# Forming the attention's probability-value product once per head group instead of once per key half

**Profile.** The page is one execution under the profiler, slowest core; times in us unless marked ns, Lnnn a source line. Parts: engine busy times, 40 slices in busy tenths (PEclk is TensorE's granted clock), DMA queues, the critical chain, the costliest instruction groups (busy, mean ns, idle before and its releaser), DMA issues.

```text
span 1514.4 us, 30006 instructions
## 1 busy us (share of the span) xinstructions
PE 1241.6 (82%) x9486; PEld 839.7 (55%) x9486; DVE 1075.8 (71%) x3012; ACT 990.4 (65%) x1910; POOL 697.4 (46%) x886
## 2 busy tenths in 40 slices
PE   5843265788899899989998999889988998888875
PEld 2422154565666666666666666666665665555543
DVE  4533533468888788887888788878887777777754
ACT  5722121357777777777777777777777777777774
POOL 4412733236544644464446544654455444444321
PEclk9965586799999999999999999999999999999986
DMA  6853565444544445444445444554444444333200
GB/s 208 274 172 119 184 201 174 141 138 150 165 149 145 145 149 152 155 151 148 151 151 158 150 148 149 159 160 148 138 135 143 137 131 128 109 114 99 66 16 15
DMA packets 169174, 216.84 MB, mean 143 GB/s; under 512 B 19002, under 2 KB 157628, under 8 KB 162492
## 3 DMA queue, kind: packets, MB, share of 16 engines
q1 hardware_dynamic: 162876, 198.15, 42.2%
q0 software_dynamic: 6144, 16.79, 3.2%
HBM read 133.33 MB, written 79.43 MB: 140 GB/s over the span
## 4 chain that ended last, share of the span: by engine, by line
PE 42%; DVE 23%; issue 15%; POOL 8%; DMA 6%; ACT 5%; SPq 1%; DVEq 0%; POOLq 0%; ACTq 0%
DVE mx L1154 9%; PE mx_pair L1430 5%; PE bank L1389 4%; PE ex_pair L1373 4%; PE bank L1505 4%; PE bank L1457 3%; DVE small L1210 3%; PE mx_pair L1351 3%; PE bank L1451 3%; PE bank L1401 3%; PE bank L1513 2%; POOL xs_d L733 2%; DVE t L1205 2%; DVE bn L970 2%; PE bank L1471 2%
## 5 line engine op out<-in xcount | busy, mean ns | idle before, releaser
L1154 DVE TENSOR_REDUCE mx<-mx_pair 128x4 f32<-128x1024 f32 x256 | 312.7, 1222 | 45.7 <-PE mx_pair L1430 44.9
L917 ACT ACTIVATE pt<-ex_pair 128x1024 f32<-128x1024 f32 x256 | 262.1, 1024 | 21.0 <-PE ex_pair L1373 20.7
L755 POOL TENSOR_TENSOR hid<-hid,t 128x256 f32<-128x256 f32 x256 | 193.4, 769 | 142.5 <-DVE t L1205 141.3
L1430 PE MATMUL mx_pair<-ks,qs 62*128 62x256 f32 x1024 | 132.1, 334 | 68.8 <-DVE mx L1154 67.2
L1389 PE MATMUL bank<-pt,va 128*32 128x256 f32 x2048 | 168.9, 402 | 3.5 <-ACT pt L917 2.5
L942 ACT ACTIVATE hid<-bank 128x256 f32<-128x256 f32 x256 | 98.5, 385 | 101.5 <-PE bank L1401 100.4
L1430 PEld LDWEIGHTS mx_pair<-ks,qs 62*128 62x128 f32 x1024 | 85.3, 196 | 141.8 <-DVE mx L1154 136.0
L714 POOL TENSOR_TENSOR rs<-ve,mhalf 128x2 f32<-128x2 f32 x96 | 68.6, 714 | 202.2 <-DVE ve L976 183.8
L1505 PE MATMUL bank<-ew,xst 128*128 x480 | 126.0, 408 | 9.3 <-ACT xst L886 7.5
L1373 PE MATMUL ex_pair<-qs,ks 64*128 64x256 f32 x1024 | 131.0, 335 | 1.8 <-ACT pt L917 1.2
L768 POOL TENSOR_TENSOR pl<-pf,ph 128x512 fp32r<-128x512 f32 x32 | 40.8, 1274 | 193.3 <-ACT ph L891 193.1
(11 more groups left out here) (218 smaller groups left out, 2732.0 us busy)
## 6 DMA issues: line engine op xcount, KB each, us to landing
ks<-ksplit_d SPq DMA_DIRECT2D x192, 128.0 KB
qs<-qsplit_d SPq DMA_DIRECT2D x192, 128.0 KB, 3.1
ys_d<-ys SPq DMA_DIRECT2D x56, 256.0 KB, 3.1
xs<-xs_d SPq DMA_DIRECT2D x24, 512.0 KB, 4.4
x<-in_x SPq DMA_DIRECT2D x32, 256.0 KB, 4.0
va<-in_ctxT SPq DMA_DIRECT2D x32, 256.0 KB, 3.7
xl<-in_x SPq DMA_DIRECT2D x32, 256.0 KB
x_d<-xl SPq DMA_DIRECT2D x32, 256.0 KB, 2.9
```

Of the source, the lines that this page charges most:

```text
L755: pool.tensor_tensor(part_, part_, t1[:, c % 2], ALU.mult).then_inc(hid_made, 1)
L917: act.activation(pt[:, slot:slot + 2].rearrange("p i a c -> p (i a c)"), ex_pair[:, :], ACT.Exp).then_inc(ex_made[u % 2], 1)
L1154: dve.tensor_reduce(mx[:, t].rearrange("p (r g j) -> p r g j", r=2, j=2)[:, :, g], mx_pair[:, :].rearrange("p (r j s) -> p r j s", r=2, j= ...
L1430: ins = pe.matmul(shared_bank(job, r)[:, j * S:(j + 1) * S], qs[par][rows, 2 * g + j, t * P:(t + 1) * P], ks[par][rows, 2 * g + j, :], sta ...
```

**Starting point.**

| | before |
|---|---|
| median of three runs | 1517.38 us (1515.87 to 1520.53) |
| profiled execution, its own time | 1516.19 us |
| span of the profiled execution | 1514.4 us |
| TensorE (PE) busy | 1241.6 us, 82% |
| VectorE (DVE) busy | 1075.8 us, 71% |
| ScalarE (ACT) busy | 990.4 us, 65% |
| GpSimd (POOL) busy | 697.4 us, 46% |
| mean granted TensorE clock | 0.924 |
| `pv` products (L1389), 256 units | 168.9 us busy, 3.5 us idle before them |
| exponentials (L917), 256 units | 262.1 us busy, 21.0 us idle before them |

**Task.**

```python
def _L1_xattn_ref(query, key, value, mask, Wq, bq, Wk, bk, Wv, bv, Wo, bo):
    q = _split_heads(query @ Wq.T + bq, B, S)
    k = _split_heads(key @ Wk.T + bk, B, S)
    v = _split_heads(value @ Wv.T + bv, B, S)
    scores = jnp.einsum('bhqd,bhkd->bhqk', q, k) / jnp.sqrt(jnp.float32(D_K))
    m = mask[:, None, :, :]
    scores = jnp.where(m == 0, jnp.float32(NEG), scores)
    p_attn = jax.nn.softmax(scores, axis=-1)
    x = jnp.einsum('bhqk,bhkd->bhqd', p_attn, v)
    x = x.transpose(0, 2, 1, 3).reshape(B, S, H * D_K)
    return x @ Wo.T + bo

x = x + _L0_xattn_ref(_layernorm(x), ctx_1024, ctx_1024, ...)   # autocorrelation attention
x = x + _L0_ffn_ref(_layernorm(x), ...)                          # 8 experts, top 1
x = x + _L1_xattn_ref(_layernorm(x), ctx_1024, ctx_1024, mask_Bx1xS2_ik0, ...)
x = x + _L1_ffn_ref(_layernorm(x), ...)                          # gated, ternary weights, INNER = 1024
```

**Modification.** The eight `pv` units of a batch element become four, one per head group: each waits for both halves' exponentials and does both halves' products in a row. The new unit stands where the second half's unit stood (tick 516 + 26g on TensorE; before, the halves stood at 503 + 26g and 516 + 26g). One semaphore `pv_done` takes the place of two, so the exponential of either half waits until the whole unit of the head group before it is done. Buffers, the products themselves and all other jobs' places stay.

```diff
     "pe": {
...
-        "pv": 10, "route": -8, "sort": -63,
+        "pv": 23, "route": -8, "sort": -63,
...
-    "exp": (8, 12), "pv": (8, 13), "out": (4, 31), "norm": (2, 3), "gate_up": (8, 8), "h_max": (2, 21),
+    "exp": (8, 12), "pv": (4, 26), "out": (4, 31), "norm": (2, 3), "gate_up": (8, 8), "h_max": (2, 21),
...
-        sc_ready, ex_made, pv_done, ot_made = sems("sc_ready", 2), sems("ex_made", 2), sems("pv_done", 2), sem("ot_made")
+        sc_ready, ex_made, pv_done, ot_made = sems("sc_ready", 2), sems("ex_made", 2), sem("pv_done"), sem("ot_made")
...
                     u = c
                     after4(act, sc_ready[u % 2], b, u // 2 + 1)
                     if u >= 2:
-                        after4(act, pv_done[u % 2], b, u // 2)
+                        after4(act, pv_done, b, u // 2)
                     else:
-                        after4(act, pv_done[u % 2], b.ago(1), 4)
+                        after4(act, pv_done, b.ago(1), 4)
...
                     g = c
-                    after4(act, pv_done[1], b, g + 1)
+                    after4(act, pv_done, b, g + 1)
...
-                    after4(dve, pv_done[1], b.ago(2), 4)
+                    after4(dve, pv_done, b.ago(2), 4)
...
                 if job == "pv":
 
-                    u = c
-                    g, key = u // 2, u % 2
-                    after4(pe, ex_made[u % 2], b, u // 2 + 1)
-                    if u == 0:
+                    g = c
+                    for key in range(2):
+                        after4(pe, ex_made[key], b, g + 1)
+                    if g == 0:
                         after(pe, va_made, b)
                         after4(pe, ot_made, b.ago(1), 4)
-                    elif key == 0:
+                    else:
                         after4(pe, ot_made, b, g)
-                    for i in range(4):
-                        r, j = i // 2, i % 2
-                        h = r * H // 2 + 2 * g + j
-                        ins = pe.matmul(obank[32 * i:32 * i + 32, 0:S], va[:, par, key, h * 32:h * 32 + 32],
-                                        pt[:, (2 * u + r) % 4, j], start=(key == 0), stop=(key == 1))
-                    ins.then_inc(pv_done[u % 2], 1)
+                    for key in range(2):
+                        for i in range(4):
+                            r, j = i // 2, i % 2
+                            h = r * H // 2 + 2 * g + j
+                            ins = pe.matmul(obank[32 * i:32 * i + 32, 0:S], va[:, par, key, h * 32:h * 32 + 32],
+                                            pt[:, 2 * key + r, j], start=(key == 0), stop=(key == 1))
+                    ins.then_inc(pv_done, 1)
```

**Predicted.** TensorE and VectorE were taken to bound the steady part in turn; plus and minus 0.57 us cancel, leaving 0.1 us per batch element, 3 us over 32: 1520 us, in effect no change, range 1507 to 1536 us.

**Outcome.** Change in run time: +2.5%.

The kernel after took 1553.61 us (median of nine runs, 1549.56 to 1563.8) against 1517.26 us (ten runs) for the kernel before on the same chip: slower by 2.5%, ratio 1.0253 with an interval of 1.0226 to 1.0279. The forecast was 1520 us, no change.

What follows compares the result with a forecast made beforehand.

Steps and rivals of the forecast that it cites:

- TensorE and VectorE bound the steady part in turn: Most of a batch element: TensorE runs without a gap, VectorE's row maxima close behind; TensorE waits twice, 1.60 and 1.12 us.
- A half's unit holds TensorE for 0.57 us, and joining two saves next to nothing: On TensorE: a half's unit holds it about 0.57 us with no gap between, so joining two saves next to nothing.
- Unit 2, out of a wait and behind it, costs 0.57 us: On TensorE: leaves a stretch ending in the 1.60 us wait, gaining nothing, and joins gapless work beside unit 3: plus 0.57 us.
- Unit 6, out of the stretch before the last row maxima and into a wait, gives back 0.57 us: On TensorE: goes from just ahead of the last row maxima into the 1.12 us wait behind them: minus 0.57 us.
- Unit 4, moved within the gapless stretch, counts as nothing: On TensorE: moves within the stretch without gaps, counted as no change in time.
- The exponentials held by the joined unit are hidden: On ScalarE: exponentials of units 4 and 6 wait for the joined unit, some 0.9 us later, hidden by 1.07 us idle.
- The strongest way to a slower end, 1532 us by the delays of ScalarE: Two 0.9 us ScalarE delays per batch element not hidden: 58 us over 32 if all stayed, 1532 us with a quarter.

**Why the prediction was wrong.**

The main cause of the measured time is where the joined units stand. In each batch element, VectorE's row maxima and TensorE's products for them take turns on one buffer, `mx_pair`. From the start of one row maximum to that of the next is a round, of 1.9 to 2.0 us for the first five of the seven in an element. Joining moves a first half's unit out of one round into the next, ahead of the product of that round. A half unit held TensorE for 0.57 us there and the joined unit holds it for 1.00 us, so in two of the rounds of each element the product comes 0.43 us later: from 1.99 and 1.98 us they grow to 2.42 us each. An element without a stretch of TensorE at half rate (called undisturbed) grows from 37.51 to 38.24 us, and 0.73 us over 32 elements are 23 of the 36 us (an estimate, since not all elements could be compared undisturbed). Moving the first half's unit of head group 2 alone, with nothing joined, made one round 2.42 us and the element 0.44 us longer, and the kernel took 1542 us. With the joined units of groups 1 and 2 behind the row-max product, and buffers enough that no exponential waits for them, both rounds were back at 1.92 and 1.91 us, the element at 37.60 us and elements 6 to 27, the steady stage, at 842.0 us (841.0 us before). The whole time came down from 1556 us, with the buffers alone, to 1537 us: less than half of the way to the 1514 us of the kernel before. So the place is shown to be the cause in elements 6 to 27; of the whole time it is the largest part that the runs show, and not all.

Point by point (unit u is the product of one head group and one key half, u = 2g + half):

- *TensorE and VectorE bound the steady part in turn.* Right, but read too coarsely. The prediction saw a long stretch in which TensorE is the limit, with two waits in it. In an undisturbed element TensorE's row-max product waits for VectorE in three of the rounds (0.63, 0.44 and 0.30 us): the limit changes within 2 us, not once in a stretch. The wait of 1.60 us that the prediction read is from an element with a stretch at half rate.
- *A half's unit holds TensorE for 0.57 us, and joining two saves next to nothing.* The 0.57 us is right; the joined unit takes 1.00 us and not 1.14 us. The 0.14 us saved in each head group did not shorten the element: it was 37.60 us even where both rounds were restored.
- *Unit 2, out of a wait and behind it, costs 0.57 us.* Right in kind, too large in size. Its new round grew by 0.43 us, and 0.13 us was gained ahead of it.
- *Unit 6, out of the stretch before the last row maxima and into a wait, gives back 0.57 us.* This is the step that failed. Moved alone, it gave nothing: 37.52 us per element and 1518 us. The last two row maxima stand 3.35 us apart with the unit in front of their product and without, because VectorE has other work in its queue between them and no idle time. The wait that the prediction saw behind the last product is one for VectorE; TensorE's earlier end only made a new wait of 0.31 us ahead of the product.
- *Unit 4, moved within the gapless stretch, counts as nothing.* Failed too. The stretch is not gapless there: the product of the round that lost the unit waited 0.30 us for VectorE already, and then 0.9 us. The round that received it grew by 0.44 us. So the terms did not cancel: 0.43 and 0.44 us added, 0.13 us gained.
- *The exponentials held by the joined unit are hidden.* Right for this kernel: they wait 0.77 to 0.78 us twice in most undisturbed elements, 76.7 us in all, and taking the waits away with twice the buffers left the element at 38.24 us and the time at 1556 us. It is right only up to a size. With the joined units later and four buffers, the exponentials waited 2.25 and 2.49 us in one of the shortest elements and the kernel took 1668 us. The Trainium skill (PSUM — Partial Sum Buffer, section "Engine vs sequencer instructions") says that ScalarE's and VectorE's queues are strictly first in, first out; that trace agrees, since VectorE then waited 2.10 us for a `th` that stood behind the held exponential.
- *The strongest way to a slower end, 1532 us by the delays of ScalarE.* The side was right, the mechanism was not, and 1553.61 us lies outside the range of 1507 to 1536 us. The range rested on the sum of the rounds being zero.

What stays open is the rest, some 13 us by the estimate above. In the two traces 22.6 of the 42.7 us came in elements 6 to 27, of which the rounds explain 22 times 0.73, some 16 us. Most of the other 6.5 us there goes with TensorE's half rate: five of the elements that were undisturbed before have a stretch at 1.2 GHz after and take 38.9 to 40.1 us, while one that had a stretch before became 1.5 us shorter. Timeline of TensorE at the start of such a stretch (at 2.4 GHz the row-max product takes 0.50 us, at 1.2 GHz 0.80 us):

```profile
771.38 0.50 PE L1431 MATMUL mx_pair<-ks,qs 62*128 62x256 f32 x4
...
773.29 0.71 PE L1431 MATMUL mx_pair<-ks,qs 62*128 62x256 f32 x4 [0.87 <-DVE mx L1154]
...
774.90 0.80 PE L1373 MATMUL ex_pair<-qs,ks 64*128 64x256 f32 x4
```

The rate fell behind the 0.87 us gap that the moved unit had left. The Trainium skill (TensorE: Matmul & The Clock Gate, section "A second HAM failure mode: psum-queue depth-cycling") describes a kernel whose short idle times between groups of products made the rate go back and forth; the gap and the fall here agree with that. But the kernel with its units behind the row-max product has a gap of 0.87 us as well and hardly such stretches in these elements, so the link is not shown.

A further 5.3 us came in elements 2 to 5. They cannot be put down to the joined units: with the first half's unit of head group 3 alone moved, these elements took 156.7 us in a run no longer than that of the kernel before, and with the joined units and eight buffers 152.7 us (152.8 us before). Another 11.9 us came in elements 28 to 32, of which five times 0.73 us are some 4 us; the granted clock fell there from 0.95 to 0.90. Both kernels with joined units and eight buffers have 188.6 us there, at 0.92 and 0.90, even the one with its rounds restored. The kernel with one half unit of group 2 moved has 186.0 us at 0.95. What brings this part was not isolated.

**What to carry to other kernels.**

Where two engines take turns on one buffer, cut the trace into single rounds and ask of each whether the engine from which work is taken was waiting, and whether the one that receives it had room. Here work taken from a round that waits gave 0.13 us or nothing, and work put ahead of the hand-over cost all of the 0.43 us by which it held TensorE longer. A wait moved to an in-order queue can be free or dear by its length: here one of 0.78 us cost nothing and one of 2.25 us added some 1.4 us to its round, so compare its length with the idle time behind it before trusting that it hides. The Trainium skill (Perfetto Trace Analysis, section "Optimization Strategy") advises to look at gaps within one regime and at what ends them; here the regimes were rounds of 2 us, and a gap of 0.30 us ahead of one product agrees with reading them one by one.

**What the runs showed that was not expected.**

- Two waits of 0.77 to 0.78 us per element on ScalarE cost nothing, and the same waits at 2.25 us and more came with a time 10% above that of the kernel before; in that trace nearly all elements also show half rate, so not all of the 10% is the wait's.
- Stretches of TensorE at half rate came in elements that had none before, at 1.5 to 1.9 us each, although the work was the same.
